# A vision block with top-4 experts: expert results scattered by token in the tile loop, eight dense items ahead of it, picked rows added on Pool

### What is the reference?

```python
def _L0_ffn_ref(x, gate_w, w1, w3, w2, sw1, sw3, sw2):      # DIM 256, HID 128, 16 experts, TOP_K 4
    xf = x.reshape(-1, dim)                                  # 2048 tokens
    probs = jax.nn.softmax(xf @ gate_w.T, axis=-1)
    top_w, top_idx = jax.lax.top_k(probs, TOP_K)
    top_w = top_w / jnp.sum(top_w, axis=-1, keepdims=True)
    combine = jnp.zeros((T, N_EXPERTS)).at[rows, top_idx].set(top_w)
    act = jax.nn.silu(jnp.einsum('td,ehd->teh', xf, w1)) * jnp.einsum('td,ehd->teh', xf, w3)
    eout = jnp.einsum('teh,edh->ted', act, w2)
    moe_out = jnp.einsum('ted,te->td', eout, combine)
    shared = jax.nn.silu(xf @ sw1.T) * (xf @ sw3.T) @ sw2.T
    return (moe_out + shared).reshape(bsz, seq_len, dim)

h = _L0_tok_ref(x, scharr)
h = h + _L0_attn_ref(_layernorm(h), ...)
h = h + _L0_ffn_ref(_layernorm(h), ...)
```

### Which lines change?

`xs` gets one more column, the row's name: `SPILL + 4 * token + k`. ACT writes the name for k = 0 beside the normed rows, and Pool adds 1 to it between the scatters of the four choices, each time after the scatter before of that token tile has landed. In the tile loop DVE makes an index from the names (unfilled slots get a place below `SPILL`), and Pool scatters the result rows with it to a new tensor `ys`, where the four rows of a token lie side by side. Behind the loop SP loads them with one contiguous DMA per token tile, ACT scales, and Pool adds them. `BEFORE` rises from 6 to 8.

```diff
-BEFORE = 6
+BEFORE = 8
+ROW = D + 1
+SPILL = TILE_MAX * P
...
-                sp.dma_start(xs_tiles[:, at(j, count)], pattern[:].unsqueeze(1).broadcast_to([P, count, D])
+                sp.dma_start(xs_tiles[:, at(j, count)], pattern[:].unsqueeze(1).broadcast_to([P, count, ROW])
...
             def load_tiles(p):
                 w(sp, sem["turned"], p - XTS + 1)
+                w(sp, sem["where_ready"], p - XTS + 1)
...
+            picks = ys[SPILL:SPILL + RTOK * TOPK].rearrange("(t p k) d -> p t k d", p=P, k=TOPK)
+
+            def load_picks(t):
+                w(sp, sem["picks_added"], t - GOT + 1)
+                sp.dma_start(got[t % GOT][:], picks[:, t]).then_inc(got_in[t % GOT], 16)
...
+            for n in range(YTS):
+                sp.wait_ge(y_stored[n], 32 * len(range(n, DUOS, YTS)))
+            for t in range(RTILES):
+                load_picks(t)
+                if t >= GOT:
+                    store_out(t - GOT)
...
             def scatter(b):
                 pool.wait_ge(sem["slots_ready"], b + 1)
-                pool.wait_ge(sem["xf_ready"], BT * (b + 1))
-                for t in range(BT):
-                    for k in range(TOPK):
+                pool.wait_ge(sem["xf_ready"], (BT + 1) * (b + 1))
+                for k in range(TOPK):
+                    for t in range(BT):
+                        if k > 0:
+                            pool.wait_ge(scattered[t], 16 * (TOPK * b + k))
+                            name = XR[:, b % 2, t, D:ROW]
+                            pool.tensor_scalar(name, name, 1.0, None, ALU.add).then_inc(sem["renamed"], 1)
+                            pool.wait_ge(sem["renamed"], BT * ((TOPK - 1) * b + k - 1) + t + 1)
                         pool.indirect_dma_start(
                             out=xs, out_offset=bass.IndirectOffsetOnAxis(ap=index[:, b, t, k:k + 1], axis=0),
-                            in_=XR[:, b % 2, t], in_offset=None).then_inc(scattered[b], 16)
+                            in_=XR[:, b % 2, t], in_offset=None).then_inc(scattered[t], 16)
+                if b + 2 < NBLK:
+                    for t in range(BT):
+                        pool.wait_ge(scattered[t], 16 * TOPK * (b + 1))
+                    pool.sem_inc(sem["block_sent"], 1)
...
             for p in range(DUOS):
+                pool.wait_ge(sem["where_ready"], p + 1)
                 pool.wait_ge(sem["y_ready"], p + 1)
-                for z, stored in enumerate((y_stored, odd_stored)):
-                    i = WORDS + 2 * p + z
-                    row = pool.value_load(table[0:1, i:i + 1], min_val=0, max_val=SLOTS + (SPARE - 1) * P)
-                    pool.dma_start(xs[bass.ds(row, P), :], tile_y[:, p % YTS, z]).then_inc(stored[p % YTS], 16)
-            for n in range(YTS):
-                pool.wait_ge(y_stored[n], 16 * len(range(n, DUOS, YTS)))
-                pool.wait_ge(odd_stored[n], 16 * len(range(n, DUOS, YTS)))
+                for z in range(2):
+                    pool.indirect_dma_start(
+                        out=ys, out_offset=bass.IndirectOffsetOnAxis(ap=where[:, p, z:z + 1], axis=0),
+                        in_=tile_y[:, p % YTS, z], in_offset=None).then_inc(y_stored[p % YTS], 16)
+
+            def picks_add(t):
+                some = got[t % GOT]
+                pool.wait_ge(sem["picks_scaled"], TOPK * (t + 1))
+                pool.tensor_tensor(some[:, 0:2], some[:, 0:2], some[:, 2:4], ALU.add).then_inc(sem["pick_part"], 1)
+                pool.wait_ge(sem["pick_part"], 2 * t + 1)
+                pool.tensor_tensor(Hb[:, t], Hb[:, t], some[:, 0], ALU.add).then_inc(sem["pick_part"], 1)
+                pool.wait_ge(sem["pick_part"], 2 * t + 2)
+                pool.tensor_tensor(Hb[:, t], Hb[:, t], some[:, 1], ALU.add).then_inc(sem["picks_added"], 1)
+
             for t in range(RTILES):
-                w(pool, sem["picks_added"], t - GOT + 1)
-                for k in range(TOPK):
-                    pool.indirect_dma_start(
-                        out=got[t % GOT][:, k], out_offset=None, in_=xs,
-                        in_offset=bass.IndirectOffsetOnAxis(ap=index[:, t // BT, t % BT, k:k + 1], axis=0)
-                        ).then_inc(got_in[t % GOT], 16)
+                picks_add(t)
...
             turn_gate(last)
+            for n in range(4, BEFORE - 2):
+                dense_hidden(n)
+                dense_out(n - 1)
             dense_hidden(BEFORE - 2)
...
                 if b >= 2:
-                    act.wait_ge(scattered[b - 2], 16 * BT * TOPK)
+                    act.wait_ge(sem["block_sent"], b - 1)
+                if b < ROUTED:
+                    act.activation(XR[:, b % 2, :, D:ROW], first[:, 3, BT * b:BT * b + BT].unsqueeze(2), ACT.Identity
+                                   ).then_inc(sem["xf_ready"], 1)
...
             gate_exp(last)
+            for n in range(4, BEFORE - 2):
+                dense_silu(n)
+                dense_high(n)
+            weights_high(15)
             dense_silu(BEFORE - 2)
             dense_high(BEFORE - 2)
-            weights_high(15)
...
-            def picks_add(t):
-                some = got[t % GOT]
-                dve.wait_ge(sem["picks_scaled"], TOPK * (t + 1))
...
+            def tile_index(p):
+                dve.wait_ge(xt_loaded[p % XTS], 32 * (p // XTS + 1))
+                dve.scalar_tensor_tensor(out=where[:, p], in0=first[:, 3, RTILES:RTILES + 2], scalar=float(2 * P * p),
+                                         in1=xt[:, p % XTS, :, D], op0=ALU.add, op1=ALU.max
+                                         ).then_inc(sem["where_ready"], 1)
...
                 if p + 2 < DUOS:
                     tile_rest(p + 2)
+                    tile_index(p + 2)
...
                 dense_low(n)
-                if n >= BEFORE + LAG:
-                    picks_add(n - BEFORE - LAG)
             dense_add(len(DENSE) - 1)
-            for t in range(len(DENSE) - BEFORE - LAG, RTILES):
-                picks_add(t)
```

More of the change, by code:

```diff
@@ L84 @@
 xfT_done xfT_copied xfT_low gate_high gate_low gateT_done gateT_copied gate_done gate_max gate_shift gate_exp top_ready keys_set replaced picked
-sum_ready combine_ready masked ranked slot_part counted slots_ready gates_ready scattered0 scattered1 scattered2
+sum_ready combine_ready masked ranked slot_part counted slots_ready gates_ready scattered0 scattered1 scattered2 scattered3
 tile_part tile_turned table_ready
-ffn_loaded staged0 staged1 staged2 staged3 staged4 w_high w_low w_mid w_late pattern_set ones16_set prefilled
+ffn_loaded staged0 staged1 staged2 staged3 staged4 w_high w_low w_mid w_late  ones16_set prefilled
 sh_h_done sh_silu sh_prod sh_high sh_low sh_out_done sh_acc
 xt_loaded0 xt_loaded1 xt_loaded2 turned x_high x_low h_done silu_done hid_ready hT_done hid_high hid_low y_done y_ready
-y_stored0 y_stored1 y_stored2 odd_stored0 odd_stored1 odd_stored2 got0 got1 got2 got3 picks_scaled pick_part picks_added out_stored
+y_stored0 y_stored1 y_stored2 where_ready renamed block_sent got0 got1 got2 got3 picks_scaled pick_part picks_added out_stored
 """.split()
@@ L95, in build @@
           wqkT, wvT, woT, ls1_rows, n1w, n1b, n2w, n2b, w1T, b1, w2T, b2_rows, ls2_rows,
-          gateT, expertsT, before_me, route, word_places, xs, out):
+          gateT, expertsT, before_me, route, word_places, xs, ys, out):
     with ExitStack() as ctx:
@@ L175, in build @@
             ls2 = sb("ls2", [P, D], until=phase)
-            pattern = sb("pattern", [P, D], until=phase)
+            pattern = sb("pattern", [P, ROW], until=phase)
             sums = sb("sums", [P, 2, NT, HEADS], until=phase)
@@ L180, in build @@
             halo_band = sb("halo_band", [HALO, 2, 2, NT, P], F32R, phase)
-            sb("between", [P, 3142 - 512 - 2560], until=phase)
+            sb("between", [P, 3142 - 512 - 2560 - 1], until=phase)
             x1 = sb("x1", [P, 2, NT, D], until=phase)
@@ L211, in build @@
             gelu = sb("gelu", [P, GELUS, BLK], until=ffn)
-        xt = sb("xt", [P, XTS, 2, D])
+        xt = sb("xt", [P, XTS, 2, ROW])
         Xhigh = sb("Xhigh", [P, 2, 2, KC, P], F32R)
@@ L218, in build @@
         sh_low = sb("sh_low", [P, BLK], F32R)
-        XR = sb("XR", [P, 2, BT, D])
+        XR = sb("XR", [P, 2, BT, ROW])
         logitsT = sb("logitsT", [EXPERTS, BLK])
@@ L236, in build @@
         gates = sb("gates", [P, RTILES, TOPK])
-        first = sb("first", [P, 3, EXPERTS])
+        first = sb("first", [P, 4, EXPERTS])
+        where = sb("where", [P, DUOS, 2], I32)
         filled = sb("filled", [P, EXPERTS])
@@ L282, in build @@
         y_stored = tuple(sem[f"y_stored{n}"] for n in range(YTS))
-        odd_stored = tuple(sem[f"odd_stored{n}"] for n in range(YTS))
         got_in = tuple(sem[f"got{n}"] for n in range(GOT))
@@ L290, in build @@
         CREDIT_HIDDEN, CREDIT_LOW = GELUS, 1
-        scattered = tuple(sem[f"scattered{b}"] for b in range(ROUTED))
+        scattered = tuple(sem[f"scattered{t}"] for t in range(BT))
```

(55 more changed lines are left out.)

### What does the profiler show before the change?

How to read it: one execution, slowest core, us unless ns; L and a number is a source line. 1 busy time by engine, 2 the same in 40 slices (tenths; PEclk the granted TensorE clock), 3 DMA queues, 4 the chain that set the end, 5 groups by cost and what they waited for, 6 DMA issues and landing times.

```text
span 703.7 us, 13474 instructions
## 1 busy us (share of the span) xinstructions
PE 608.3 (86%) x3883; PEld 469.0 (67%) x3883; DVE 478.6 (68%) x1167; ACT 376.7 (54%) x1015; POOL 338.8 (48%) x316
## 2 busy tenths in 40 slices
PE   1478988989899898998997979889799999999892
PEld 0355665746657566575665968778579999987772
DVE  4446768679686896869874647575885555448885
ACT  3144545546455374554757567672555666544553
POOL 3471442715436263312364655747752333337773
PEclk9788999989999899899999999999999999999996
DMA  3310807135080440714001203415234555423443
GB/s 114 89 46 25 269 1 251 44 124 170 1 289 2 161 130 1 246 45 149 0 1 29 86 0 114 139 62 182 105 106 143 178 171 180 146 73 113 128 130 110
DMA packets 58925, 76.61 MB, mean 109 GB/s; under 512 B 7016, under 2 KB 50936, under 8 KB 58616
## 3 DMA queue, kind: packets, MB, share of 16 engines
q1 hardware_dynamic: 51192, 54.98, 25.0%
q0 software_dynamic: 7680, 20.98, 8.7%
HBM read 31.75 MB, written 44.04 MB: 108 GB/s over the span
## 4 chain that ended last, share of the span: by engine, by line
PE 42%; DVE 27%; ACT 11%; issue 10%; POOL 5%; DMA 3%; DVEq 0%; SPq 0%; ACTq 0%; POOLq 0%
PE bank L591 18%; PE bank L601 5%; POOL picked L577 5%; PE bank L635 4%; PE bank L699 4%; ACT prob L1051 3%; DVE root L1306 3%; PE bank L715 3%; DVE negmax L1393 2%; DVE root L1309 2%; PE bank L904 2%; PE bank L656 2%; DVE root L1311 2%; DVE pT L1399 2%; DMA picked<-xs,index 2%
## 5 line engine op out<-in xcount | busy, mean ns | idle before, releaser
L1051 ACT ACTIVATE prob<-bank,negmax 128x128 f32<-128x128 f32 (+1 forms) x256 | 105.0, 426 | 65.1 <-DVE negmax L1393 64.9
L699 PE MATMUL bank<-idf,prob 128*128 128x128 f32 x384 | 64.8, 293 | 14.7 <-ACT prob L1051 14.7
L1399 DVE COPY pT<-bank 128x512 f32<-128x512 f32 x96 | 65.5, 682 | 12.5 <-PE bank L699 12.5
L1393 DVE TENSOR_REDUCE negmax<-bank 128x2 f32<-128x512 f32 (+1 forms) x96 | 64.7, 680 | 3.8 <-PE bank L690 3.1
L570 POOL DMA_DIRECT2D xs<-tile_y x64 | 34.7, 541 | 67.2 <-issue 67.2
L553 POOL DMA_INDIRECT xs<-XR,index x48 | 48.4, 1009 | 30.1 <-DVE index L1587 16.4
L699 PEld LDWEIGHTS bank<-idf,prob 128*128 128x128 f32 x384 | 42.0, 144 | 28.6 <-ACT prob L1051 19.3
L450 POOL TENSOR_TENSOR qkr<-rcos,rsin 128x512 f32<-128x512 f32 x16 | 20.3, 1270 | 84.5 <-DVE rsin L1359 84.5
L690 PEld LDWEIGHTS bank<-QKT 64*128 64x128 f32 x256 | 35.4, 185 | 32.6 <-issue 32.6
L577 POOL DMA_INDIRECT picked<-xs,index x48 | 48.3, 1007 | 16.8 <-issue 15.0
L1051 ACT ACTIVATION_READ_ACCUMULATOR prob<-bank,negmax 128x1 f32 x256 | 54.0, 211 | 0.0
(11 more groups left out here) (206 smaller groups left out, 1657.6 us busy)
## 6 DMA issues: line engine op xcount, KB each, us to landing
xs<-pattern SPq DMA_DIRECT2D x6, 4224.0 KB, 14.7
xt<-xs SPq DMA_DIRECT2D x64, 128.0 KB, 2.2
xs<-tile_y POOLq DMA_DIRECT2D x64, 128.0 KB, 2.2
staged<-in_expertsT SPq DMA_DIRECT2D x17, 384.0 KB, 3.9
xin<-in_x SPq DMA_DIRECT2D x24, 256.0 KB, 7.1
result<-Hb SPq DMA_DIRECT2D x16, 128.0 KB, 2.0
xs<-pattern SPq DMA_DIRECT2D x1, 1280.0 KB, 11.2
w<-in_w1T SPq DMA_DIRECT2D x1, 1024.0 KB, 4.9
```

The lines of the kernel that those rows point to most:

```text
L699: mm = pe.transpose(TP[n % 2][:, q * P:q * P + P], prob[:, n % 2, q * P:q * P + P], idf[:])
L1051: a = act.activation(prob[:, n % 2, h * keys:h * keys + keys], S[k][:, h * keys:h * keys + keys], ACT.Exp, bias=negmax[:, u, n, h:h + 1], ...
L1393: dve.tensor_reduce(negmax[:, u, n, 0:heads], S[k][:].rearrange("p (h k) -> p h k", h=heads), AX.X, ALU.max, negate=True).then_inc(sem["ne ...
L1399: dve.tensor_copy(pT[:, n // 3 % 2, 4 * (n % 3):4 * (n % 3) + 4], TP[n % 2][:].rearrange("p (q k) -> p q k", q=4)).then_inc(sem["pT_copied ...
```

### How long did it take before?

| what | value |
|---|---|
| time, median of 3 runs | 706.83 us (705.84 to 711.61) |
| profiled execution; its span | 706.0 us; 703.7 us |
| busy in the span | PE 608.3 (86%), DVE 478.6 (68%), ACT 376.7 (54%), POOL 338.8 (48%) |
| scatters of block 0; of blocks 1 and 2 (POOL L553) | 439.8 to 460.5; 467.8 to 510.2 us |
| tile loop on PE | 523.3 to 621.9 us, 32 pairs, 3.08 us each |
| PE from 640 to 660 and from 660 to 680 us | busy 17.85 and 17.33 of 20 us |
| last dense product; last add of picked rows; end | 695.6; 699.6; 703.7 us |

### What happened to the run time?

Slower: a run takes 1.1% more time than it did.

The changed kernel takes 713.49 us (median of 20 runs, 706.91 to 716.96) against 706.19 us (20 runs of the kernel before): a ratio of 1.0109, 95% interval 1.0081 to 1.0137. It is 1.1% slower.

What follows compares the result with a forecast made beforehand. Pool's gathers were taken to bound the last stage, PE the loop. Without gathers: 680.5 + 1.7 + 4 x 2.8 = 693.4, plus 4.1 to the end, 697.5, plus 2.3 over the span: about 699.5 us, range 693 to 707.

Steps and rivals of the forecast that it cites:

- The mechanism that was to bring the gain: Last stage: plain loads replace Pool's gathers, and DVE's adds go to Pool, so dense items no longer wait for them.
- the sum: Last stage: 680.5 + 1.7 + 4 x 2.8 = 693.4 us for the last add, then 4.1 to the end, 697.5.
- The forecast's last step: End: 697.5 us plus the 2.3 that the profiled execution has over its span, given as about 699.5.
- two more dense items move the tile loop by 8.4 us: Front: two items moved ahead of the tile loop delay it 8.4 us; the first item behind it starts at 630.3.
- 4.1 us from the last add to the end: End of the program: 4.1 us from the last add to the end, taking 693.4 to 697.5.
- the last scatter at 520 us: Front: renaming moves the last scatter from 510 to about 520 us, still ahead of the first tile at 531.7.
- the estimated 0.4: Front, last two blocks: each of 24 renamings of rows on Pool was estimated at 0.4 us.
- stay PE's at an unchanged length: Tile loop: two scatters cost 2.6 us, less than the 3.08 of a pair, so PE still sets the loop.
- The forecast's way to a slower kernel: Tile loop: scatters of 1.43 us need 3.46 a pair, adding 12 us, time 712; slower by over 1% had chance 0.08.
- the dense items behind the loop at 4.2 us: Last stage: without gathers and DVE's adds, dense items run at the 4.17 us of one before the picks begin.
- 50.2 forecast: Last stage: ACT passes the last item at 680.5 us, with the first item behind the loop starting at 630.3.
- Pool's adds at 2.8 us per token tile: Last stage: Pool needs 1.27 + 2 x 0.65 us and gaps, 2.8 a tile, for four tiles behind the last item.

### Why was the prediction wrong?

The forecast was 6.2 us less from the first dense product on, and 699.5 us. Measured were 7.6 us more in that part, and 713.5 us. The mechanism that was to bring the gain is there; two costs that the sum didn't have, both Pool's, outweigh it. The forecast's last step also has a slip that decides nothing: the 697.5 us of its sum and the 2.3 us that an execution takes over its span make 699.8 us, not 699.5.

**The main cause: a row of Pool's weight splits fell on a DVE instruction that needs two operands from SBUF.** The forecast let two more dense items move the tile loop by 8.4 us; the front, from the first dense product to the first product of a tile with expert weights, grew by 14.5 (36.7 to 51.2 us). In the changed kernel Pool splits the late expert weights (it subtracts their rounded high part, in SBUF) when its scatters are done, four in a row from 516.50 to 523.64 us. DVE's low part of a dense item (the same subtraction on activations, 0.69 us elsewhere) began at 517.77 and took 6.42, and PE waited 5.37 us for it. Before, the row had three splits and began 22.5 us after the first dense product instead of 35.0; its end cost a low part 0.8 us. With nothing changed but that Pool starts the splits behind the low parts, that low part took 0.68 us, the front 45.0 us, which is 36.7 plus the two items, and the kernel 708.04 us, the time of the kernel before (ratio 1.0004). Wherever in the kept traces a low part met a row of two, three or four splits, it ended 0.54 to 0.56 us behind the row's last split. That it is the operands which matter is read from a contrast, and no run changed them: a DVE instruction of the same kind and size with one operand in PSUM (`sh_hid`) ran at 527.06 us inside such a row, with the splits started a little later, and took its 0.69 us.

The Trainium skill, "SBUF — State Buffer", section "Who interferes with whom", says that a DVE instruction with two SBUF inputs contends with a GpSimd instruction that reads SBUF, and that one with at most one SBUF input (outside DVE's two-port modes) doesn't. The trace agrees with both: 6.42 us instead of 0.69 for the low part, and 1.66 us for four adds with one operand in PSUM under the same row of splits, against 1.65 outside it. The Trainium skill, same page, section "SBUF: two separate sides", has the one that starts first hold the shared ports for its whole instruction while the other blocks. One split is 1.8 us here, but the low part waited for the whole row and took 6.42 us; what lets it wait across several instructions stays open.

After the idle stretch PE also ran slower: its granted clock fell in the 5.37 us of idling and was 0.5 (1.2 GHz) from 521.0 to 527.8 us, then 1.0 (2.4 GHz) again, and 24 products from 524.25 us on took 6.04 us, against 4.35 at full clock from 510.34 us on. The 5.4 us of waiting and the 1.7 us of slower products make 7.1 us, one more than the 6.1 that the front is over its forecast; with the splits behind the low parts PE waited that 1.0 us for the rows of the first tile instead.

**The second cost: the end was sized from the wrong instruction.** The forecast added 4.1 us from the last add to the end, as the kernel before has it. But Pool's drain, the entry with which its queue ends the program, ends 9.23 to 9.25 us after Pool's last instruction, in both kernels. Before, the last instruction was a gather at 694.2 and the drain ended with the stores, at 703.5, which hid it. With the adds on Pool the drain follows the very last add: 9.5 us to the end. A memset of 0.10 us on Pool behind the last add made the kernel before take 712.35 us, 5.7 us of waiting for the drain in it; with the last four token tiles added by DVE the changed kernel's last stage, from the first dense product behind the tile loop to the end, fell from 73.1 to 65.0 us, of which the earlier add is 2.8.

**The later scatters.** The forecast put the last scatter at 520 us on the clock of the kernel before, some 10 us later than there; it was 12.5 us later, counted from the first dense product: 0.5 us for each of the 24 renamings instead of the estimated 0.4, for which there was no row. In the changed kernel that was still in time for the first tile, because the long low part held PE up as well; with the splits behind the low parts the first tile waited 1.0 us for its rows. With six items in front and all else of the change kept, PE waited 7.5 us for them, and the front took 44.9 us. So the two items in front do cover the scatters, all but that 1.0 us, but the delay also put the row of splits where it hurt.

**The tile loop** was to stay PE's at an unchanged length. Its pairs are unchanged (3.03 us each from the fifth on, in both kernels); its start lost 1.8 us: loads now wait for an index that DVE makes behind a dense add, and PE waits 1.4 us for the fourth pair. The forecast's way to a slower kernel, scatters of 1.43 us in the loop, didn't happen: they took 0.97 us.

**What held:** the dense items behind the loop at 4.2 us without the gathers, ACT's scaling of the last four token tiles 50.4 us after the first of them (50.2 forecast), and Pool's adds at 2.8 us per token tile. With both costs taken out, the splits behind the low parts and the last adds on DVE, the kernel took 699.61 us, ratio 0.9875 (0.9832 to 0.9919), and the part compared 209.8 us against 216.0. So these two costs are what turned the gain into a loss. That the 209.8 us are the forecast's sum to a tenth is luck in part: the front was 0.6 us shorter than forecast, the loop 2.0 longer, and the last stage, with DVE's quicker adds, 1.3 shorter.

The part ahead of the dense items shows no cost in the profiles. Rows of 1,028 bytes instead of 1,024 took longer to prefill (17.8 to 20.0 us in the changed kernel and its variants, 14.7 and 14.8 in two traces of the kernel before, one with a memset on Pool at its end), but the first dense product came at 481.51 us in the changed kernel, at 485.25 to 488.01 in its five variants, and at 487.71 and 487.43 in those two. No run changed the row length alone.

### What carries over to other kernels?

When a change moves work on Pool in time, look which DVE instructions with both operands in SBUF then fall into a gapless row of Pool's SBUF work, and let the row start behind such an instruction instead of wherever Pool gets free. Before the last work of a kernel is given to an engine, look in the trace where that engine's drain at the end of the program ends, beside the landing of the last stores. SP's wait doesn't tell: it is 0.2 us in the kernel before, where the drain ends with the stores, and also with the last four adds on DVE, where it ends 4.6 us ahead of them. A stretch that a queue of one engine holds up (the gathers here) can be worth taking away, but its gain is only what the next thing in line leaves.

### What did the runs show of the hardware?

- Pool's drain at the end of the program ended 9.23 to 9.25 us after Pool's last instruction, be it an indirect DMA, an add of 0.72 us or a memset of 0.10 us. The drains of ACT, DVE and PE ended within 0.1 us of their engine's last instruction (ACT's in the changed kernel at 689.01 us after 688.98).
- A DVE subtraction with both operands in SBUF didn't get between Pool's subtractions that follow each other without a gap: it ended 0.55 us behind the last of them, after 3.76, 6.42 and 7.26 us for 0.69 us of work. A DVE product as large, with one operand in PSUM, took 0.69 us under such a row.
